# Attention with an MX-quantised layer on eight cores: the row maxima of units 1 to 3 turned by a transposing DMA

**Profile.** One profiled execution on the slowest core, in us unless ns is written; L12 is line 12 of the kernel. 1 busy time (PEld: TensorE's weight loads), 2 busy tenths in 40 slices (PEclk: granted clock), 3 DMA queues, 4 the chain that ended last, 5 costly groups with the idle time before them and its releaser, 6 DMA issues.

```text
span 122.7 us, 3127 instructions; the slowest of 8 cores (121.4 to 122.7 us)
## 1 busy us (share of the span) xinstructions
PE 113.1 (92%) x1153; PEld 49.9 (41%) x1153; DVE 103.4 (84%) x185; ACT 89.0 (73%) x179; POOL 40.9 (33%) x114
## 2 busy tenths in 40 slices
PE   6999998999899999998999998998998999999940
PEld 2376453567433333333432333433323434474530
DVE  4037788998799979899999899999899899859952
ACT  4036566450998899899999999999989999871020
POOL 7701905502225013885783502501650010100000
PEclk9999999999999999999999999999999999999995
DMA  3993432433557733000002130000000000000001
GB/s 95 179 298 113 137 81 87 118 110 76 146 140 246 159 64 113 4 0 5 0 0 39 30 120 11 5 0 0 5 3 0 5 0 0 5 0 0 3 0 43
DMA packets 4997, 7.49 MB, mean 61 GB/s; under 512 B 962, under 2 KB 3346, under 8 KB 4982
## 3 DMA queue, kind: packets, MB, share of 16 engines
q1 hardware_dynamic: 4982, 7.29, 22.7%
HBM read 5.75 MB, written 1.53 MB: 59 GB/s over the span
## 4 chain that ended last, share of the span: by engine, by line
PE 68%; ACT 18%; DVE 7%; issue 4%; DVEq 0%; ACTq 0%
PE ps L649 19%; ACT probs L863 12%; PE ps L632 11%; PE ps L598 10%; PE ps L442 9%; DVE pmax L968 4%; PE ps L493 3%; PE ps L461 2%; PE ps L552 2%; PE ps L545 2%; ACT outT L874 1%; PE ps L679 1%; PE ps L448 1%; ACT KS L832 1%; ACT k_wide L828 1%
## 5 line engine op out<-in xcount | busy, mean ns | idle before, releaser
L968 DVE TENSOR_REDUCE pmax<-ps 128x2 f32<-128x1024 f32 x64 | 75.0, 1218 | 5.4 <-PE ps L598 5.0
L863 ACT ACTIVATE probs<-ps 128x512 f32<-128x512 f32 x128 | 67.2, 607 | 2.9 <-PE ps L632 2.7
L649 PE MATMUL ps<-probs,VS 128*9 128x256 f32 x512 | 38.3, 381 | 1.6 <-ACT outT L874 1.6
L632 PE MATMUL ps<-QS,KS 51*128 51x256 bf16 x256 | 34.8, 272 | 1.2 <-ACT probs L863 0.6
L598 PE MATMUL ps<-KS,QS 51*128 51x512 bf16 x128 | 34.9, 384 | 0.5 <-ACT KS L832 0.2
L632 PEld LDWEIGHTS ps<-QS,KS 51*128 51x128 bf16 x256 | 13.8, 94 | 27.8 <-issue 10.5
L1241 POOL COPY QS<-mrows 3x64 bf16<-3x64 bf16 x52 | 11.9, 229 | 10.4 <-DVE mrows L982 7.8
L649 PEld LDWEIGHTS ps<-probs,VS 128*9 128x9 f32 x512 | 8.4, 88 | 15.3 <-ACT probs L863 9.3
L598 PEld LDWEIGHTS ps<-KS,QS 51*128 51x128 bf16 x128 | 10.1, 93 | 7.7 <-DVE pmax L968 3.8
L442 PE MATMUL ps<-warm 128*128 128x512 bf16 x37 | 10.6, 453 | 1.0 <-DVE warm L934 1.0
L1227 POOL TENSOR_TENSOR mparts<-negm,zeros 128x4 bf16<-128x4 f32 x7 | 1.5, 213 | 25.9 <-DVE negm L975 25.9
(11 more groups left out here) (146 smaller groups left out, 112.9 us busy)
## 6 DMA issues: line engine op xcount, KB each, us to landing
k_parts<-k_bf SPq DMA_DIRECT2D x8, 120.0 KB
KS<-k_parts SPq DMA_DIRECT2D x10, 96.0 KB
KS<-k_parts SPq DMA_DIRECT2D x10, 64.0 KB
late_sb<-w_late SPq DMA_DIRECT2D x1, 579.5 KB, 10.9
x_sb<-xT SPq DMA_DIRECT2D x2, 256.0 KB, 4.5
x_sb<-xT SPq DMA_DIRECT2D x1, 512.0 KB, 6.9
tab_sb<-tables SPq DMA_DIRECT2D x1, 512.0 KB, 6.1
KS<-k_parts SPq DMA_DIRECT2D x10, 32.0 KB
```

What stands on the lines that cost most here:

```text
L632: mm = pe.matmul(bank(b)[:, half * SQ:(half + 1) * SQ], KS[rows, unit, kb * P:(kb + 1) * P], QS[rows, unit, :], start=True, stop=True)
L649: mm = pe.matmul(ps[tile * QUAD:tile * QUAD + VW, PVB, 0:SQ], VS[:, 2 * pairs + half, 2 * unit + g, :], probs[:, j % PROBS, g, half * SQ:( ...
L863: act.activation(probs[:, j % PROBS, g, :], bank(b), ACT.Exp, scale=INV_TEMP).then_inc(ring_read, 1)
L968: dve.tensor_reduce(pmax[:, unit % 2, 2 * qt:2 * qt + 2, kc], ps[:, b:b + 2, :], AX.X, ALU.max).then_inc(r_used, 1)
```

**Timings so far.**

- time, median of 3 runs (lowest, highest): 124.47 us (124.35, 124.5)
- profiled execution, its own time: 124.47 us
- span of its slowest core (of all cores): 122.7 us (121.4 to 122.7)
- mean granted TensorE clock, by core: 0.984 to 0.995
- TensorE matmul busy: 113.1 us (92%)
- VectorE busy: 103.4 us (84%)
- ScalarE busy: 89.0 us (73%)
- GpSimd busy: 40.9 us (33%)

**Task.**

```python
ct_q = x @ Wd_q_w + Wd_q_b
query = heads(ct_q @ Wu_q_w + Wu_q_b) + heads(rope(ct_q @ Wq_r_w + Wq_r_b))
ct_kv = x @ Wd_kv_w + Wd_kv_b
key = heads(ct_kv @ Wu_k_w + Wu_k_b) + heads(rope(x @ Wk_r_w + Wk_r_b))
value = heads(ct_kv @ Wu_v_w + Wu_v_b)            # 16 heads of 8, 2048 rows
attn = softmax(einsum('bhqd,bhkd->bhqk', query, key) / scale)
out = einsum('bhqk,bhkd->bhqd', attn, value)
x = layernorm(x + out @ Wo_w + Wo_b)
# second layer: x and weight rounded in blocks of 32 to a 6-bit grid with block scales
x = layernorm(x + xd @ wd.T + bias)
```

**Patch.** For units 1, 2 and 3 GpSimd writes the three parts into a wider tile `mwide` (64 columns for a head instead of 32). SyncE then issues one transposing DMA of 128x256 bf16 into `mturned`, in which the three parts of head g of all 128 queries stand in rows 64g to 64g+2, waits for it, issues two plain DMAs that put these rows into `QS`, and waits for them. TensorE waits for these (`m_placed`). VectorE's transposition and GpSimd's copies stay for units 0 and 4 to 7. In SyncE's queue unit 1 comes after the tables and before the loads of unit 5 (`n == 3`), unit 2 after the loads of unit 6, unit 3 after the four small loads that follow. The counts of the semaphores are adapted.

```diff
@@ constants
+QUEUED_EARLY = 2
+QUEUED_AT = 3
+QUEUED = (1, 2, 3)
@@ tiles and helper
+        mwide = sb("mwide", [P, QT, 2 * HALF], BF16)
+        mturned = sb("mturned", [P, QT, P], BF16)
+        def by_engines(unit):
+            return len([u for u in range(unit) if u not in QUEUED])
@@ SyncE
+                def queued_max(n, unit):
+                    sp.wait_ge(m_split, 4 * (unit + 1))
+                    sp.dma_start_transpose(mturned[:], mwide[:].rearrange("p t c -> p (t c)")).then_inc(m_flipped, 16)
+                    sp.wait_ge(m_flipped, 16 * (n + 1))
+                    for g in range(2):
+                        sp.dma_start(QS[max_rows(g), unit, :],
+                                     mturned[max_rows(g)].rearrange("p t q -> p (t q)")).then_inc(m_placed, 16)
+                    sp.wait_ge(m_placed, 16 * 2 * (n + 1))
+
                 sp.wait_ge(k_stored, 16 * 2 * NC)
                 for n, units in enumerate(LOADS):
                     if n >= 2:
                         sp.wait_ge(k_loaded[n - 2], 16 * 2 * len(RUNS))
                     if n == 3:
                         sp.dma_start(tab_sb[:], tables).then_inc(tab_loaded, 16)
+                    if n == QUEUED_AT:
+                        queued_max(0, QUEUED[0])
                     for g in range(2):
                         load(g, k_parts, units, KS[:, QUICK + units.start:QUICK + units.stop, :], k_loaded[n])
+                queued_max(1, QUEUED[1])
                 sp.wait_ge(k_loaded[STORED - 2], 16 * 2 * len(RUNS))
...
+                for n, unit in enumerate(QUEUED[QUEUED_EARLY:]):
+                    queued_max(n + QUEUED_EARLY, unit)
                 sp.wait_ge(turned_split, 4)
@@ TensorE, tail_pair and exps_and_fills
-                        pe.wait_ge(max_set, 8 * (j // 8 + 1))
+                        if j // 8 in QUEUED:
+                            pe.wait_ge(m_placed, 16 * 2 * (QUEUED.index(j // 8) + 1))
+                        else:
+                            pe.wait_ge(max_set, 8 * (by_engines(j // 8) + 1))
@@ VectorE
-                        if i == last_max(unit) + (2 if 1 <= unit <= 5 else 1):
+                        if unit not in QUEUED and i == last_max(unit) + (2 if 1 <= unit <= 5 else 1):
                             turn_max(unit)
@@ GpSimd
                 pool.memset(mparts[:], 0.0).then_inc(consts_set, 1)
+                pool.memset(mwide[:], 0.0).then_inc(wide_set, 1)
@@ split_max
                     def part(i):
+                        if unit in QUEUED:
+                            return mwide[:].rearrange("p t (g c) -> p t g c", g=2)[:, :, :, i]
                         return mparts[:, :, :, i]
...
-                    if unit:
-                        pool.wait_ge(m_turned, unit)
+                    if unit in QUEUED:
+                        pool.wait_ge(wide_set, 1)
+                        if unit != QUEUED[0]:
+                            pool.wait_ge(m_flipped, 16 * QUEUED.index(unit))
+                    elif unit:
+                        pool.wait_ge(m_turned, by_engines(unit))
@@ GpSimd's loop over the units
                     split_max(unit)
-                    place_max(unit)
-                    pool.wait_ge(max_set, 8 * (unit + 1))
+                    if unit not in QUEUED:
+                        place_max(unit)
+                        pool.wait_ge(max_set, 8 * (by_engines(unit) + 1))
```

More of the change, by code:

```diff
@@ L281, in build @@
         m_turned, max_set = sem("m_turned"), sem("max_set")
+        wide_set, m_flipped, m_placed = sem("wide_set"), sem("m_flipped"), sem("m_placed")
         pv_done, out_evac = sem("pv_done"), sem("out_evac")
@@ L980, in turn_max @@
                     if unit:
-                        dve.wait_ge(max_set, 8 * unit)
+                        dve.wait_ge(max_set, 8 * by_engines(unit))
                     dve.transpose(mrows[:].rearrange("p t g q -> p (t g q)"),
@@ L988, in split_last @@
                     dve.wait_ge(neg_ready, NP)
-                    dve.wait_ge(m_turned, LAST_UNIT)
+                    dve.wait_ge(m_turned, by_engines(LAST_UNIT))
                     dve.tensor_tensor(mparts[:, :, :, 0], neg, none, ALU.add).then_inc(m_split, 1)
@@ L998, in place_last @@
                 def place_last():
-                    dve.wait_ge(m_turned, NP)
+                    dve.wait_ge(m_turned, by_engines(NP))
                     for k in range(P // QUAD):
@@ L1235, in place_max @@
                 def place_max(unit):
-                    pool.wait_ge(m_turned, unit + 1)
+                    pool.wait_ge(m_turned, by_engines(unit) + 1)
                     for k in range(P // QUAD):
```

**Predicted.** The prediction took TensorE to set the end, with 68% of the chain that ended last. It summed 124.5 - 0.3 + 3.8 + 0.5 + 0.5 = 129.0 us, range 126.0 to 134.0 us.

**Effect.** The edit cost 1.3% of the run time.

| | before | after |
|---|---|---|
| time, median (lowest, highest) | 124.48 us (124.35, 124.56) | 126.15 us (125.34, 126.53) |
| ratio after / before, 95% interval | | 1.0132 [1.0109, 1.0154] |
| time of the profiled execution | 124.47 us | 125.34 us |
| span of its slowest core | 122.7 us (core 1) | 123.6 us (core 7) |
| TensorE / VectorE / ScalarE / GpSimd busy | 113.1 / 103.4 / 89.0 / 40.9 us | 113.1 / 103.0 / 89.1 / 35.6 us |

The change makes the kernel slower by 1.3%, a loss of 1.67 us.

The account below looks back on a forecast made before the run.

Parts of the forecast that it names:

- the wait for unit 1: At unit 1's first score product: rows placed at about 46 us, wanted at 42.14 us, so TensorE stands still about 3.8 us.
- the turning DMA waits behind the tables: In SyncE's queue at unit 1: the 64 KB to be turned queue behind 512 KB of tables, landing near 43.5 us.
- Unit 2 was put at 0.5 us: At unit 2: turning DMA issued behind delayed loads, placed near 57 us, wanted at 52.91 plus 3.8 us; some 0.5 us.
- Unit 3 was put at 0.5 us: At unit 3: the queue is empty and the wait about as small as unit 2's, 0.5 us.
- The gain was put at 0.3 us at most: Three VectorE transpositions and 24 GpSimd copies go away, none on the chain that ended last; credited at most 0.3 us.

**Why the prediction was wrong in size and right in direction.**

The forecast was 129.0 us against 126.15 us measured. It held that TensorE, which works in order, would stand still for the maxima of the queued units, mostly for those of unit 1; that is what happened. The stated range, 126.0 to 134.0 us, held the time only just. The loss was forecast as 4.5 us and was 1.67 us, because the wait for unit 1 was put at twice to five times its size.

**Main cause of the measured outcome.** The way of the maxima through SyncE's queue ends after TensorE asks for them, and most of the loss is unit 1's, where the 512 KB of tables stand ahead in the same queue. The way is 2.4 us for the turning DMA and 2.5 to 2.8 us for the two placing DMAs, one behind the other: 4.9 us in a quiet queue, against 3.4 us for VectorE's transposition and GpSimd's copies at unit 3. TensorE asks 5.4 to 5.6 us after the split at unit 1, about 6.3 us at unit 2, and 4.7 us at unit 3 in the kernel before. With only unit 1 queued the kernel took 125.70 us, 1.26 us more than before: behind the tables its turning DMA took 3.1 to 4.6 us. With only unit 3 queued it took 124.78 us, 0.34 us more, with nothing else in the queue. With the tables issued behind unit 1 in the full change, unit 1 was turned in 2.4 us, TensorE did not wait for it on any core, and the kernel took 125.20 us. With GpSimd placing the turned rows in 0.85 us it took 124.10 us and no core waited, against 124.44 us for the kernel before.

**The step that failed: unit 1's wait, put at 3.8 us.** In the profiled execution of the changed kernel it was 0 to 0.74 us by core, and with unit 1 alone in the queue 0.30 to 1.83 us. The sum was: tables issued at 36.39 us, landed at 42.5, unit 1 turned at 43.5 and placed at 46, with TensorE asking at 42.14. The slowest core of the changed kernel has 34.48, 39.60, 39.93 and 42.5 us, and without the wait TensorE would have gone on at 41.8. The tables account for 2.9 us of the miss: they were issued 1.9 us earlier and took 5.1 us instead of 6.1 us to land. Another 0.67 us is the time between their landing and the turned tile, put at 1 us and measured at 0.33 us. The placing DMAs, put at 2 to 2.5 us, took 2.55 us.

The landing of the tables was read from one core of one execution, and it varies. There they landed 0.4 us after TensorE asked for unit 1. On the seven other cores of that execution they landed 0.3 to 3.6 us before it asked, in the changed kernel 2.2 to 4.6 us before, and with unit 1 alone 1.1 to 3.3 us before. With unit 3 alone they took up to 7.2 us and landed on one core 0.2 us after TensorE asked. Of the 40 cores of the five traces in which the tables stand at this place, only these two had them land so late. As an estimate, a landing like the one that the forecast read would cost 42.5 + 0.33 + 2.55 - 41.9 = 3.4 us, close to the 3.8 us: the error is to have taken a rare case for the typical one. What makes the start and the landing of the tables vary so much is not shown. The profiled execution of the changed kernel was 0.8 us faster than its median, so its typical wait for unit 1 is probably longer than the traced one; no trace shows it.

**That the turning DMA waits behind the tables was right.** On core 7 of the changed kernel it was issued 1.9 us after them and landed 0.33 us after them. With unit 1 alone it landed 0.34 to 0.37 us after them on seven of eight cores; moved ahead of them it took 2.4 us on every core. The Trainium skill's page "DMA: Bandwidth & Descriptors" says under "Queues, rings and completion order" that each DMA engine takes the descriptors of a ring in the order in which they stand; the traces agree, by these 0.33 to 0.37 us.

**Unit 2 was put at 0.5 us and cost nothing** in the traced execution on seven cores, and 0.16 us on the eighth: on core 7 its rows were placed at 52.8 us and TensorE asked at 53.1. The forecast had it behind loads that a 3.8 us stop had delayed; without that stop they were out in time. Its own numbers, placed at 57 us against 52.91 + 3.8 us, give 0.3 us and not 0.5. Only when the tables were moved, which delayed these loads, did TensorE wait for unit 2 on most cores, 0.2 to 0.95 us.

**Unit 3 was put at 0.5 us and cost 0.4 to 0.65 us** in the changed kernel, and 0.3 us when it alone went through the DMAs. The forecast gave no sum for it. The sizes assumed for unit 2, 3 us to turn and 2 us to place, held as a sum and not one by one: 2.4 us and 2.5 to 2.8 us were measured. In the changed kernel 0.4 us of the way was a gap between the issues of the two placing DMAs, whose cause stays open.

**The gain was put at 0.3 us at most, and that is about what it is.** Each VectorE transposition takes 0.30 us. Without it the stage before unit 1 is 0.19 us shorter, where VectorE is busy without a gap for 7 us before TensorE asks, the stage before unit 3 is 0.06 us shorter and the one before unit 2 not at all, as the stages of the kernel in which GpSimd places the rows show. That kernel was 0.34 us faster than the kernel before, with 0.12 to 0.44 us inside the interval.

**What to carry to other kernels.**

Before a step moves from compute engines to a DMA chain, hold the whole chain, each issue and landing with the waits between, against the time until the in-order consumer asks, separately for each place: here 4.9 us were too long at unit 3, where there were only 4.7, and at unit 1, where there were 5.4 to 5.6, up to 2.2 us more behind a 512 KB load were. Move only the link that frees the busy engine, and leave the last small copy to an engine with time to spare: 0.85 us on GpSimd took the place of 2.5 us and more. Read when a DMA lands from all cores, and from more than one execution where there is one, and set it against the time at which the consumer on the same core asks: here that margin differed by 4.0 us between the cores of one execution, and the slowest core's was a rare one. Look for what is still in the same queue ahead of a DMA that somebody waits for.

**What the runs showed of the hardware.**

- A transposing DMA of 128x256 bf16 within SBUF landed 2.3 to 2.45 us after its issue in an otherwise quiet queue, and it held SyncE's queue for 1.2 to 2.3 us, where most plain loads of this kernel held it for 0.3 to 0.5 us.
- A placing DMA of 1.5 KB took 1.64 to 1.68 us from its issue to its landing, and 0.64 to 0.81 us of the queue. The Trainium skill's page "DMA: Bandwidth & Descriptors" gives, under "Anatomy of one DMA — SWDGE (gpsimd) path", a fixed cost of about 2 us for a DMA issued from GpSimd. Every DMA here is issued from SyncE, so no run shows that figure; the measured 1.64 us is 0.4 us below it.
- GpSimd copied 3x256 bf16 in 0.39 us, against 0.23 us for 3x64: four times the elements for 1.7 times the time.
